# Reordering the last two head pairs, the residual sum and the router of a one-block transformer kernel

## Chip, cores and metric

The kernel runs on the 8 cores of one Trainium2 chip, with one sequence of the batch on each core; the cores exchange nothing. The metric is the device time of the slowest core in microseconds, as the median of several runs.

## What is computed

The input is 8 sequences of 512 tokens with 128 features. The block is pre-norm attention and a pre-norm mixture of experts, both with a residual:

```python
x = x + attention(layernorm(x))      # 16 heads of 64, softmax over 512 keys, W_out, b_out
x = x + experts(layernorm(x))        # a shared expert, and the best 2 of 8 by logits + beta

# experts(xt):
logits = xt @ gate_w.T
_, idx = top_k(logits + beta, 2)
c = zeros((B, 8)).at[rows, idx].add(sigmoid(logits[idx]))
h = silu(xt @ gate_proj) * (xt @ up_proj)          # for each expert, 256 wide
out = sum_e c[:, e] * (h_e @ down_proj_e) + shared_expert(xt)
```

## The kernel before

Everything is held on the chip. A fp32 operand of a product is split into a high part in the fast fp32 format of TensorE and a low part (the rest), and a product is three passes: high by high, high by low, low by high (`split3`). The high part is made by ScalarE, the low part by VectorE or GpSimd as a subtraction. The order of each engine's work is written out by hand, and the engines wait for each other by semaphores that count up.

**Attention** goes over 8 units u = 0 to 7, a pair of heads each (`LAST` = 7). A unit's work:

- `pe_max(u, j)`, four pieces j: rough scores, from which VectorE takes row maxima (`dve_max`). All four maxima are transposed (`pe_mt`, L386), made into a row (`dve_mr`, L761) and put by two DMAs (`put_m`) beside q as one more contraction row, so that the scores come out with the maximum taken off.
- `pe_scores(u, i)`, four pieces i = 2h + half (two heads h). Each waits until the bank's last piece was read. For u = 7 a piece holds half of the queries, in eight passes of 256 columns instead of four of 512.
- `act_exp(u, i)`: two activations of ScalarE, one into fp32 (`e32`, L697), one into fp16 (`prob`, L698). `p_low(u, i)`, L711, is the low part of prob: `e32` less `prob`, both in SBUF. GpSimd makes it, except for three (`LOW_VECTOR`: (6,3), (7,0) and (7,3)), which VectorE makes.
- `pe_pv(u, h)`: prob by values. `dve_norm(u, h)` divides by the sum (L769, L772); `pe_ot(u)` transposes o (L451); `act_oh` (L717) and `dve_ol` (L729) split it; `pe_y(u)` adds its output projection into `x_bank`.

A unit v = u + 1 has its maxima computed while unit u has its scores. `pe_y(0)` to `pe_y(3)` are kept for the tail, to fill it. In between GpSimd splits the expert weights (`expert_lo`, L273), which SyncE loads.

**The tail**: `pe_tail_pv` and `pe_tail_pv_last` are the values of unit 7, `pe_tail_ot(j)` its transposes, `act_oc(j)` (L724) copies them to `o_chan`. Two results leave it. Channel by token, `x_bank` holds the projection of the first seven units; VectorE adds the bias and the input to it in `dve_ya` (L782, into `yT`); GpSimd splits `o_chan` into `oT` (L1091, L1093), and a `split3` adds unit 7 for the residual of the end. Token by channel, `x2_bank` gets transposes of `yT` (L646), on which `pe_tail_x2(j)` adds unit 7 in plain fp32 (L621); of it VectorE and ScalarE make the second layernorm (L202 to L220), whose result is transposed (`ln_transpose`), copied (`xT_high`, L231 on ScalarE for the second half, `xT_high_vector`, L235 on VectorE for the first) and split (`xT_low`, L239). `keep_warm` are transposes into a free bank that nothing reads.

**The experts** n = 0 (shared) to 8, each in two halves k: `up_gate` and `up_value` (three passes each), `silu(n, k)` on ScalarE (L1269), `scaled(n, k)` and `product(n, k)` on VectorE (L1163, L1169), `h_high` on ScalarE (L966), `h_low` on GpSimd (L972), `down` (L944 to L946). The router runs on VectorE as a row of small steps behind the logits, L1135 to L1156, each of which waits for the one before: sum, largest eight, their index, two masks (`both`, `mask`), `cw` by mask, and the split of c into `c_pad`. TensorE transposes it (L935), VectorE copies it (L1178), and `bcast(n)` (L895) spreads expert n's weights over the partitions.

Of the kernel before, what the change touches and what calls it, by code (L numbers as in the profile page):

```python
# [18 lines left out]
P = 128  # L19
L = 512  # L20
D = 128
# [3 lines left out]
KT = L // P  # L25
# [14 lines left out]
def build_program():  # L40
# [15 lines left out]
    with ctx:  # L56
# [176 lines left out]
        def xT_high_vector(dve):  # L233
            dve.wait_ge(s_tr, 3)
            dve.tensor_copy(xT_hi[:, HALF[0]], xT_bank[2][:, 0:H]).then_inc(s_xv, 1)  # L235

        def xT_low(dve, g):
            dve.wait_ge(s_xv, 1) if g == 2 else dve.wait_ge(s_xh, min(g, 2) + 1)
            dve.tensor_tensor(xT_lo[:, HALF[g % 2]], xT_bank[g][:, 0:H],  # L239
                              xT_hi[:, HALF[g % 2]].bitcast(F32), ALU.subtract).then_inc(s_xl, 1)  # L240
# [319 lines left out]
        def pe_unit_last(pe):  # L560

            u, v = LAST - 1, LAST
            pe_max_early(pe, u, v)
            pe_max_second(pe, v)
            pe_scores(pe, u, 1)
            pe.wait_ge(s_mx, 4 * v + 1)
            pe_max(pe, v, 2)
            pe.wait_ge(s_mx, 4 * v + 2)
            pe_max(pe, v, 3)
            pe_scores(pe, u, 2)  # L570
            pe.wait_ge(s_mx, 4 * v + 3)
            pe_pv_first(pe, u - 1, 1)
            pe_pv(pe, u - 1, 1, range(KT)).then_inc(s_pv, 1)
            pe_mt(pe, v)
            pe_scores(pe, u, 3)
            pe_ot(pe, u - 1)
            pe_pv_first(pe, u, 0)
            pe_pv(pe, u, 0, range(KT)).then_inc(s_pv, 1)
            pe_scores(pe, v, 0)
            pe.wait_ge(s_wo, 2)  # L580
            pe_y(pe, KEPT)
# [33 lines left out]
        def pe_tail_x2(pe, j):  # L615

            pe.wait_ge(s_oc, j + 1)
            for i in range(HT):
                ts = slice((j * HT + i) * P, (j * HT + i + 1) * P)
                dst = x2_bank[j][:, i * D:(i + 1) * D]  # L620
                last = pe.matmul(dst, o_chan[:, ts], raw_wo[:, LAST], start=False, stop=(i == HT - 1))  # L621
            last.then_inc(s_x2, 1)

        def pe_tail(pe):

            pe_scores(pe, LAST, 1)
            pe.wait_ge(s_mr, LAST + 2)
            pe_pv_first(pe, LAST - 1, 1)
            pe_pv(pe, LAST - 1, 1, range(KT), k_bank).then_inc(s_pv, 1)
            pe_y(pe, LAST - 2)  # L630
            pe_scores(pe, LAST, 2)
            pe_ot(pe, LAST - 1)
            pe_scores(pe, LAST, 3)
            pe_y(pe, 0)
            pe_tail_pv(pe, 0, 0)
            pe_y(pe, 1)
            pe_tail_pv(pe, 0, 1)
            pe_y(pe, 2)
            pe_tail_pv(pe, 1, 0)
            pe_y(pe, 3)  # L640
            pe_y(pe, LAST - 1)
            pe_tail_pv_last(pe)
            pe_tail_ot(pe, 0)
            for t in range(KT):
                pe.wait_ge(s_ya, t // HT + 1)
                pe.matmul(x2_bank[t // HT][:, (t % HT) * D:(t % HT + 1) * D], yT[:, t * P:(t + 1) * P], ident[:, :],  # L646
                          is_transpose=True, start=(t % HT == 0), stop=False)
            pe_tail_ot(pe, 1)
            pe_tail_x2(pe, 0)
            pe_tail_x2(pe, 1)  # L650
            keep_warm(pe, quarter[2], 5)
            pe.wait_ge(s_osp, 2)
            split3(pe, x_bank[:, :], wo[:, LAST, 0], wo[:, LAST, 1], oT[:, 0], oT[:, 1], stop=False)
            ln_transpose(pe, 2)
            keep_warm(pe, quarter[2], 2)
            ln_transpose(pe, 3)
            keep_warm(pe, quarter[2], 6)

# [164 lines left out]
        def dve_unit_last(dve):  # L823

            u, v = LAST - 1, LAST
            for j in range(4):
                dve_max(dve, v, j)
            dve_mr(dve, v)
            dve_norm_head(dve, u - 1, 1)
            dve_norm_head(dve, u, 0)  # L830
            p_low(dve, u, 3)
            dve_ol(dve, u - 1)

# [3 lines left out]
        def dve_tail(dve):  # L837

            dve_norm_head(dve, LAST - 1, 1, k_bank)
            p_low(dve, LAST, 0)  # L840
            dve_tail_norm(dve, 0, 0)
            dve_ol(dve, LAST - 1)
            dve_tail_norm(dve, 0, 1)
            p_low(dve, LAST, 3)
            dve_tail_norm(dve, 1, 0)
            dve_ya(dve)
            dve_tail_norm(dve, 1, 1)
            for j in range(2):
                dve.wait_ge(s_x2, j + 1)
                ln_stats(dve, 2 + j)  # L850
                ln_aggr(dve, 2 + j)
            for j in range(2):
                ln_norm(dve, 2 + j)
            xT_high_vector(dve)
            for j in range(2):
                xT_low(dve, 2 + j)

# [56 lines left out]
        def up(pe, n):  # L914
# [8 lines left out]
            for k in range(MT):  # L923
                up_gate(pe, n, k).then_inc(m_g, 1)
                if k == 0 and n == 0:
                    logits(pe, 1).then_inc(s_lg, 1)
                if k == 1 and n == 1:
                    bcast(pe, 1)
                up_value(pe, n, k).then_inc(m_u, 1)
                if k == 0 and n == 1:  # L930

                    pe.wait_ge(s_rt, router_steps[0])
                    pe.wait_ge(s_cz, 1)
                    for t in range(KT):
                        last = pe.transpose(ct_bank[:, t * P:(t + 1) * P],  # L935
                                            c_pad[:, t].bitcast(F32), ident[:, :])
                    last.then_inc(s_ct, 1)

        def down_half(pe, n, k, bank, cols, start, stop):
# [60 lines left out]
        with nc.Block() as block:  # L1000
# [101 lines left out]
            def _(dve):  # L1102
# [29 lines left out]

                dve.wait_ge(s_gs, 3)
                dve.wait_ge(s_sg, 1)
                n = step(dve.tensor_tensor(zb, lg_bank, by_expert(gate[:, NE:]), ALU.add))  # L1135
                dve.wait_ge(s_rt, n)
                for t in range(KT):
                    n = step(dve.max(top[:, t, :], zb[:, t, :]))
                dve.wait_ge(s_rt, n)
                for t in range(KT):  # L1140
                    n = step(dve.max_index(idx[:, t, :], top[:, t, :], zb[:, t, :]))
                half = step(dve.tensor_scalar(cw, sig, 0.5, 0.5, ALU.mult, ALU.add))
                dve.wait_ge(s_rt, n)
                n = step(dve.tensor_copy(tmp, idx[:, :, :]))
                dve.wait_ge(s_rt, max(n, half))
                n = step(dve.tensor_tensor(both[:, :, :, :], iota8[:, :].unsqueeze(1).unsqueeze(1).to_broadcast([P, KT, 2, NE]),
                                           tmp[:, :, 0:2].unsqueeze(3).to_broadcast([P, KT, 2, NE]), ALU.is_equal))
                dve.wait_ge(s_rt, n)
                n = step(dve.tensor_tensor(mask, both[:, :, 0, :], both[:, :, 1, :], ALU.add))
                dve.wait_ge(s_rt, n)  # L1150
                n = step(dve.tensor_tensor(cw, cw, mask, ALU.mult))
                dve.wait_ge(s_rt, n)
                dve.wait_ge(s_cz, 1)
                n = step(dve.tensor_copy(c_hl[:, :, 0, :], cw))
                dve.wait_ge(s_rt, n)
                n = step(dve.tensor_tensor(c_hl[:, :, 1, :], cw, c_hl[:, :, 0, :].bitcast(F32), ALU.subtract))  # L1156
                router_steps.append(n)

                def scaled(n, k):
# [5 lines left out]
                def product(n, k):  # L1165
# [3 lines left out]
                    dve.tensor_tensor(hf[:, n % 2, k], u_bank[k], (sc if n > 0 else sl)[:, k], ALU.mult).then_inc(m_h, 1)  # L1169

                def late_low(i):
                    part = slice(i % 2 * (WE // 2), (i % 2 + 1) * (WE // 2))
                    expert_lo(dve, LATE[i // 2], part).then_inc(s_ev, 1)

                for k in range(MT):
                    product(0, k)
                dve.wait_ge(s_ct, 1)
# [24 lines left out]
            def _(act):  # L1202
# [31 lines left out]
                for u in range(1, LAST):  # L1234
# [7 lines left out]
                    act_exp(act, u, 3)  # L1242
                    act_oh(act, u - 1)
                    if u + 2 < NPAIR:
# [4 lines left out]

                act_exp(act, LAST, 0)  # L1250
                act_exp(act, LAST, 1)
                act_exp(act, LAST, 2)
                act_oh(act, LAST - 1)
                act_exp_last(act)
                for j in range(2):
                    act_oc(act, j)
                for j in range(2):
                    ln_rstd(act, 2 + j)
                act.preload_act_table_set("silu_and_others")
                xT_high(act, 3)  # L1260
                act.wait_ge(s_lg, 1)
# [25 lines left out]
            def _(pe):  # L1287
# [16 lines left out]
                logits(pe, 0)  # L1304
                pe.wait_ge(s_xl, 4)
                up(pe, 0)

                up(pe, 1)
                down(pe, 0)
                bcast(pe, 2)  # L1310
# [43 lines left out]
```

## Time and profile before

| | before |
|---|---|
| median of 3 runs | 171.03 us (170.85 to 171.03) |
| profiled run, its time | 171.12 us |
| its span on the slowest core | 169.3 us (other cores 167.0 to 169.3) |
| TensorE busy | 159.6 us, 94% |
| VectorE, ScalarE, GpSimd busy | 119.5, 118.7, 117.0 us |
| granted TensorE clock, mean | 0.997 to 1.000 |

The profile shows the slowest core, core 1. Its frame starts at the first instruction; attention ends near 119 us, the router near 128 us, and the experts run to the end. Between the span and the time of the run lie 1.8 us. A line of a timeline gives the start and the duration; an operation's end is their sum, and successive ones of one engine overlap a little. A product's first column leaves the array before its listed end, so that passes follow each other at 0.24 us for 512 columns and at 0.12 us for 256, though each is listed longer.

### The profile page before, as it was taken

The page shows a single profiled execution, that of the slowest core. Times are in us where ns is not written, and L with a number is a line of the kernel's source. Part 1 is how long each engine was busy: PE and PEld are TensorE (multiplying, and loading weights), DVE is VectorE, ACT ScalarE, POOL GpSimd, SP SyncE. Part 2 cuts the span into 40 slices and gives each one's busy share as a digit, 9 for nine tenths or more (in the row PEclk, how much of TensorE's full clock was granted, in tenths as well). Part 3 has the DMA queues.
Part 4 walks back from the last instruction along what each step waited for, and adds up shares of the span by engine and source line. Part 5 has one row for each costly group of instructions (what it writes and reads, how often), then busy time and mean ns, then how long its engine had stood idle before and what let it go on. Part 6 is the DMA issues. An engine that isn't in the chain of part 4 may idle for free.

```text
span 169.3 us, 3694 instructions; the slowest of 8 cores (167.0 to 169.3 us)
## 1 busy us (share of the span) xinstructions
PE 159.6 (94%) x1414; PEld 121.7 (72%) x1414; DVE 119.5 (71%) x207; ACT 118.7 (70%) x167; POOL 117.0 (69%) x83
## 2 busy tenths in 40 slices
PE   6798999899999999999999899999897999999993
PEld 6575677678668578668667488977685877777762
DVE  6527776668768766976877936555846999899674
ACT  3447797799988998989979976982635556465570
POOL 5109995996898999997997559793404456666662
PEclk9999999999999999999999999999999999999999
DMA  6890396493495595793893996200000000000001
GB/s 73 244 306 1 73 217 180 90 214 72 119 227 127 140 208 128 183 206 81 207 217 71 226 220 183 100 0 6 0 0 2 0 0 4 0 0 0 0 0 62
DMA packets 7489, 17.72 MB, mean 105 GB/s; under 512 B 1272, under 2 KB 2096, under 8 KB 7472
## 3 DMA queue, kind: packets, MB, share of 16 engines
q1 hardware_dynamic: 7472, 17.49, 43.0%
q8 instruction: 11, 0.18, 0.4%
q14 instruction: 6, 0.05, 0.1%
HBM read 6.18 MB, written 0.26 MB: 38 GB/s over the span
## 4 chain that ended last, share of the span: by engine, by line
PE 72%; DVE 9%; ACT 5%; SPq 4%; DMA 4%; issue 3%; POOL 2%; DVEq 0%; ACTq 0%
PE scores L420 8%; PE scores L421 6%; PE scores L186 5%; PE scores L188 5%; PE scores L187 5%; PE ox_bank L186 4%; PE ox_bank L432 3%; PE ox_bank L944 3%; PE ox_bank L376 3%; PE ox_bank L433 3%; PE ox_bank L434 3%; PE ox_bank L187 2%; PE ox_bank L188 2%; DMA xn<-x 2%; PE ox_bank L945 2%
## 5 line engine op out<-in xcount | busy, mean ns | idle before, releaser
L711 POOL TENSOR_TENSOR prob<-e,prob 128x1024 f16<-128x1024 f32 x29 | 62.1, 2145 | 13.4 <-ACT prob L698 13.0
L697 ACT ACTIVATE e<-scores 128x1024 f32<-128x1024 f32 x31 | 31.8, 1025 | 8.4 <-PE scores L421 4.5
L972 POOL TENSOR_TENSOR qk<-prob,qk 128x512 fp32r<-128x512 f32 x16 | 20.7, 1294 | 22.5 <-ACT qk L966 22.5
L698 ACT ACTIVATE prob<-scores 128x1024 f16<-128x1024 f32 x31 | 31.8, 1025 | 0.0
L420 PE MATMUL scores<-qk 128*128 128x512 f32 (+1 forms) x64 | 25.4, 405 | 0.2 <-DMA qk<-m_row 0.2
L421 PE MATMUL scores<-qk 65*128 65x512 f32 (+1 forms) x64 | 23.1, 369 | 0.0
L432 PE MATMUL ox_bank<-v_hl,prob 128*128 128x65 f16 x224 | 22.8, 193 | 0.2 <-DVE mx L750 0.2
L433 PE MATMUL ox_bank<-v_hl,prob 128*128 128x64 f16 x224 | 22.7, 195 | 0.0
L434 PE MATMUL ox_bank<-v_hl,prob 128*128 128x65 f16 x224 | 22.6, 192 | 0.0
L432 PEld LDWEIGHTS ox_bank<-v_hl,prob 128*128 128x128 f16 x224 | 20.5, 96 | 2.6 <-DVE mx L750 1.5
L750 DVE TENSOR_REDUCE mx<-ox_bank 128x2 f32<-128x1024 f32 x14 | 17.2, 1225 | 5.5 <-PE ox_bank L376 5.0
L433 PEld LDWEIGHTS ox_bank<-v_hl,prob 128*128 128x128 f16 x224 | 20.7, 97 | 0.1
L434 PEld LDWEIGHTS ox_bank<-v_hl,prob 128*128 128x128 f16 x224 | 20.8, 99 | 0.0
L1269 ACT ACTIVATE e<-scores 128x512 f32<-128x512 f32 x18 | 10.8, 598 | 12.6 <-PE scores L188 12.6
L750 DVE TENSOR_REDUCE mx<-qk_bank 128x2 f32<-128x1024 f32 x14 | 17.1, 1220 | 2.6 <-PE qk_bank L376 2.6
L420 PEld LDWEIGHTS scores<-qk 128*128 128x128 f32 x64 | 12.1, 189 | 6.6 <-issue 5.4
L186 PE MATMUL scores<-xT,w_exp 128*128 128x512 f32 x36 | 14.5, 402 | 0.8 <-DVE prob L1169 0.8
L188 PE MATMUL scores<-xT,w_exp 128*128 128x512 f32 x36 | 14.1, 391 | 0.0
L187 PE MATMUL scores<-xT,w_exp 128*128 128x512 f32 x36 | 14.1, 391 | 0.0
L1163 DVE TENSOR_TENSOR e<-qk_bank,e 128x512 f32<-128x512 f32 x16 | 11.0, 686 | 3.9 <-ACT e L1269 3.0
L421 PEld LDWEIGHTS scores<-qk 65*128 65x128 f32 x64 | 12.2, 190 | 1.2
L1169 DVE TENSOR_TENSOR prob<-scores,e 128x512 f32<-128x512 f32 x17 | 11.7, 691 | 1.4
(220 smaller groups left out, 386.0 us busy)
## 6 DMA issues: line engine op xcount, KB each, us to landing
qk<-nat SPq DMA_DIRECT2D x14, 384.0 KB, 4.0
qk<-nat SPq DMA_DIRECT2D x42, 128.0 KB, 3.9
raw<-experts SPq DMA_DIRECT2D x9, 384.0 KB, 3.6
raw<-wv SPq DMA_DIRECT2D x1, 512.0 KB, 6.2
raw<-wqk SPq DMA_DIRECT2D x1, 512.0 KB, 7.8
raw<-wo SPq DMA_DIRECT2D x1, 512.0 KB, 8.6
xn<-x SPq DMA_DIRECT2D x2, 128.0 KB, 3.2
raw<-wqk SPq DMA_DIRECT2D x1, 256.0 KB, 6.7
```

The costliest lines, as they stand in the source:

```text
L186: pe.matmul(out_ap, sta_hi, mov_hi, start=start, stop=False)
L187: pe.matmul(out_ap, sta_hi, mov_lo, start=False, stop=False)
L188: return pe.matmul(out_ap, sta_lo, mov_hi, start=False, stop=stop)
L420: pe.matmul(dst, k1[:, u % 2, h, ts], q1[:, u % 2, h, qs], start=True, stop=False)
L421: last = pe.matmul(dst, k2[0:R, u % 2, h, ts], q2[0:R, u % 2, h, qs], start=False, stop=True)
L432: pe.matmul(dst, hi, v[:, 0:HD + 1], start=(t == 0), stop=False)
L433: pe.matmul(dst[:, 0:HD], hi, v[:, HD + 1:], start=False, stop=False)
L434: last = pe.matmul(dst, lo, v[:, 0:HD + 1], start=False, stop=(t == KT - 1))
L697: act.activation(e32[:, i % 2, :], s_bank[i % 2][:, :], ACT.Exp, scale=SCALE)
L698: act.activation(prob_at(u, i, 0), by_tile(u, s_bank[i % 2][:, :]), ACT.Exp, scale=SCALE).then_inc(s_exp, 1)
L711: eng.tensor_tensor(prob_at(u, i, 1), by_tile(u, e32[:, i % 2, :]), prob_at(u, i, 0), ALU.subtract).then_inc(lows, 1)
L750: dve.reduce_max(out, max_pair(u, j)[:, :].rearrange("p (b k) -> p b k", b=2), AX.X).then_inc(s_mx, 1)
```

## The change

- `pe_unit_last` (units 6 and 7): scores(6,1) go ahead of the second maxima, scores(6,2) ahead of the last, and scores(6,3) ahead of the transpose of the maxima instead of behind it.
- ScalarE: oh(5) goes behind exp(7,0), oh(6) behind the last exp. VectorE: p_low(7,0) goes ahead of ol(5), and ol(6) and the norms of unit 7 are reordered.
- Tail: y(5) goes behind scores(7,2); the last values go ahead of y(0) to y(3) by one place each, and ahead of three projections; y(6) becomes the last of the row. The product of `o_chan` is put into `x2_bank` first and `yT` is added to it, through a plain product with the identity instead of a transpose. Two passes of the last projection go ahead of the normalised transposes, the third between them.
- Second layernorm: ScalarE copies the first half of xT, VectorE the second; the table load goes behind the copy.
- `up_first`: the second logits go between the two halves of the first gate product. VectorE does product(0,0) behind the largest eight and product(0,1) behind `both`; the transposes of c go behind gate(1,1), and bcast(1) behind value(1,1).

```diff
         def xT_high_vector(dve):
-            dve.wait_ge(s_tr, 3)
-            dve.tensor_copy(xT_hi[:, HALF[0]], xT_bank[2][:, 0:H]).then_inc(s_xv, 1)
+            dve.wait_ge(s_tr, 4)
+            dve.tensor_copy(xT_hi[:, HALF[1]], xT_bank[3][:, 0:H]).then_inc(s_xv, 1)
...
             pe_max_early(pe, u, v)
+            pe_scores(pe, u, 1)
             pe_max_second(pe, v)
-            pe_scores(pe, u, 1)
             pe.wait_ge(s_mx, 4 * v + 1)
             pe_max(pe, v, 2)
+            pe_scores(pe, u, 2)
             pe.wait_ge(s_mx, 4 * v + 2)
             pe_max(pe, v, 3)
-            pe_scores(pe, u, 2)
             pe.wait_ge(s_mx, 4 * v + 3)
             pe_pv_first(pe, u - 1, 1)
             pe_pv(pe, u - 1, 1, range(KT)).then_inc(s_pv, 1)
+            pe_scores(pe, u, 3)
             pe_mt(pe, v)
-            pe_scores(pe, u, 3)
             pe_ot(pe, u - 1)
...
-                last = pe.matmul(dst, o_chan[:, ts], raw_wo[:, LAST], start=False, stop=(i == HT - 1))
+                pe.matmul(dst, o_chan[:, ts], raw_wo[:, LAST], start=(i == 0), stop=False)
+            pe.wait_ge(s_ya, j + 1)
+            for i in range(HT):
+                ts = slice((j * HT + i) * P, (j * HT + i + 1) * P)
+                dst = x2_bank[j][:, i * D:(i + 1) * D]
+                last = pe.matmul(dst, yT[:, ts], ident[:, :], start=False, stop=(i == HT - 1))
             last.then_inc(s_x2, 1)
...
+            pe_scores(pe, LAST, 2)
             pe_y(pe, LAST - 2)
-            pe_scores(pe, LAST, 2)
+            pe_scores(pe, LAST, 3)
             pe_ot(pe, LAST - 1)
-            pe_scores(pe, LAST, 3)
+            pe_tail_pv(pe, 0, 0)
             pe_y(pe, 0)
-            pe_tail_pv(pe, 0, 0)
+            pe_tail_pv(pe, 0, 1)
             pe_y(pe, 1)
-            pe_tail_pv(pe, 0, 1)
+            pe_tail_pv(pe, 1, 0)
+            pe_tail_pv_last(pe)
             pe_y(pe, 2)
-            pe_tail_pv(pe, 1, 0)
+            pe_tail_ot(pe, 0)
             pe_y(pe, 3)
+            pe_tail_ot(pe, 1)
             pe_y(pe, LAST - 1)
-            pe_tail_pv_last(pe)
-            pe_tail_ot(pe, 0)
-            for t in range(KT):
-                pe.wait_ge(s_ya, t // HT + 1)
-                pe.matmul(x2_bank[t // HT][:, (t % HT) * D:(t % HT + 1) * D], yT[:, t * P:(t + 1) * P], ident[:, :],
-                          is_transpose=True, start=(t % HT == 0), stop=False)
-            pe_tail_ot(pe, 1)
-            pe_tail_x2(pe, 0)
-            pe_tail_x2(pe, 1)
-            keep_warm(pe, quarter[2], 5)
+            pe.wait_ge(s_ol, LAST)
+            for j in range(2):
+                pe_tail_x2(pe, j)
+            pe.wait_ge(s_osp, 1)
+            pe.matmul(x_bank[:, :], wo[:, LAST, 0], oT[:, 0], start=True, stop=False)
+            pe.matmul(x_bank[:, :], wo[:, LAST, 1], oT[:, 0], start=False, stop=False)
+            keep_warm(pe, quarter[2], 7)
+            ln_transpose(pe, 2)
             pe.wait_ge(s_osp, 2)
-            split3(pe, x_bank[:, :], wo[:, LAST, 0], wo[:, LAST, 1], oT[:, 0], oT[:, 1], stop=False)
-            ln_transpose(pe, 2)
-            keep_warm(pe, quarter[2], 2)
+            pe.matmul(x_bank[:, :], wo[:, LAST, 0], oT[:, 1], start=False, stop=False)
             ln_transpose(pe, 3)
-            keep_warm(pe, quarter[2], 6)
+            keep_warm(pe, quarter[2], 3)
...
             p_low(dve, u, 3)
+            p_low(dve, v, 0)
             dve_ol(dve, u - 1)
...
             dve_norm_head(dve, LAST - 1, 1, k_bank)
-            p_low(dve, LAST, 0)
             dve_tail_norm(dve, 0, 0)
+            p_low(dve, LAST, 3)
+            dve_tail_norm(dve, 0, 1)
+            dve_tail_norm(dve, 1, 0)
             dve_ol(dve, LAST - 1)
-            dve_tail_norm(dve, 0, 1)
-            p_low(dve, LAST, 3)
-            dve_tail_norm(dve, 1, 0)
+            dve_tail_norm(dve, 1, 1)
             dve_ya(dve)
-            dve_tail_norm(dve, 1, 1)
...
+            xT_low(dve, 2)
             xT_high_vector(dve)
-            for j in range(2):
-                xT_low(dve, 2 + j)
+            xT_low(dve, 3)
...
             for k in range(MT):
                 up_gate(pe, n, k).then_inc(m_g, 1)
-                if k == 0 and n == 0:
-                    logits(pe, 1).then_inc(s_lg, 1)
                 if k == 1 and n == 1:
-                    bcast(pe, 1)
-                up_value(pe, n, k).then_inc(m_u, 1)
-                if k == 0 and n == 1:
 
                     pe.wait_ge(s_rt, router_steps[0])
...
                     last.then_inc(s_ct, 1)
+                up_value(pe, n, k).then_inc(m_u, 1)
+
+        def up_first(pe):
+
+            wait_split(pe, 0)
+            up_gate(pe, 0, 0, HALF[0])
+            pe.wait_ge(s_xl, 4)
+            logits(pe, 1).then_inc(s_lg, 1)
+            up_gate(pe, 0, 0, HALF[1]).then_inc(m_g, 1)
+            up_value(pe, 0, 0).then_inc(m_u, 1)
+            up_gate(pe, 0, 1).then_inc(m_g, 1)
+            up_value(pe, 0, 1).then_inc(m_u, 1)
...
                 dve.wait_ge(s_rt, n)
+                product(0, 0)
                 for t in range(KT):
                     n = step(dve.max_index(idx[:, t, :], top[:, t, :], zb[:, t, :]))
...
+                product(0, 1)
                 dve.wait_ge(s_rt, n)
                 n = step(dve.tensor_tensor(mask, both[:, :, 0, :], both[:, :, 1, :], ALU.add))
...
-                for k in range(MT):
-                    product(0, k)
                 dve.wait_ge(s_ct, 1)
...
-                    act_oh(act, u - 1)
+                    if u < LAST - 1:
+                        act_oh(act, u - 1)
...
                 act_exp(act, LAST, 0)
+                act_oh(act, LAST - 2)
                 act_exp(act, LAST, 1)
                 act_exp(act, LAST, 2)
+                act_exp_last(act)
                 act_oh(act, LAST - 1)
-                act_exp_last(act)
...
+                xT_high(act, 2)
                 act.preload_act_table_set("silu_and_others")
-                xT_high(act, 3)
...
-                pe.wait_ge(s_xl, 4)
-                up(pe, 0)
-
+                up_first(pe)
                 up(pe, 1)
+                bcast(pe, 1)
                 down(pe, 0)
```

## Rows read from the trace of the kernel before

**Rows 1.** waits of TensorE from 88 to 130 us: in total, times, longest (us)

```profile
PE ox_bank L186 <- POOL oT L1093: 0.8, 1, 0.8
PE scores L186 <- DVE prob L1169: 0.8, 1, 0.8
```

**Rows 2.** the chain that ended last: start us, us, what

```profile
99.88 2.40 DMA qk<-m_row
```

**Rows 3.** timeline of TensorE: start, duration (us), engine, line, operation, out<-in

```profile
100.13 0.66 PE L451 MATMUL qk_bank<-ident,xn 128*128 128x128 f32 x4
...
102.42 0.36 PE L420 MATMUL scores<-qk 128*128 128x256 f32 x1 [0.16 <-DMA qk<-m_row]
...
107.37 0.28 PE L420 MATMUL scores<-qk 128*128 128x256 f32 x1
...
108.33 0.60 PE L451 MATMUL qk_bank<-ident,o_sb 128*128 128x128 f32 x4
...
116.86 0.38 PE L646 MATMUL qk_bank<-ident,yT 128*128 128x128 f32 x2
...
118.40 0.71 PE L621 MATMUL scores<-raw 128*128 128x128 f32 x4
```

**Rows 4.** timeline of VectorE from 99 to 123 us

```profile
99.25 0.28 DVE L761 TENSOR_SCALAR m_row<-qk_bank 8x128 fp32r<-8x128 f32 x1 [1.04 <-PE qk_bank L386]
...
102.51 0.42 DVE L772 TENSOR_TENSOR o_sb<-ox_bank,rec 128x256 f32<-128x256 f32 x1
103.02 1.43 DVE L711 TENSOR_TENSOR prob<-e,prob 128x1024 f16<-128x1024 f32 x1
105.13 0.75 DVE L729 SCALAR_TENSOR_TENSOR oT<-qk_bank,first_s,oT 128x512 fp32r<-128x512 f32 x1 [0.68 <-ACT oT L717]
...
107.36 1.67 DVE L711 TENSOR_TENSOR prob<-e,prob 128x1024 f16<-128x1024 f32 x1
...
116.06 0.88 DVE L782 SCALAR_TENSOR_TENSOR yT<-ox_bank,first_s,yT 128x256 f32<-128x256 f32 x2 [0.94 <-PE ox_bank L188]
...
119.15 0.49 DVE L202 BATCH_NORM_STATS2 stats<-scores 128x6 f32<-128x128 f32 x2
...
122.09 0.42 DVE L239 TENSOR_TENSOR xT<-scores,xT 128x256 fp32r<-128x256 f32 x1
```

**Rows 5.** timeline of GpSimd from 101 to 108 us

```profile
101.23 2.14 POOL L711 TENSOR_TENSOR prob<-e,prob 128x1024 f16<-128x1024 f32 x1 [1.70 <-ACT prob L698]
103.33 4.62 POOL L273 TENSOR_TENSOR w_exp<-raw,w_exp 128x768 fp32r<-128x768 f32 x2
```

**Rows 6.** timeline of ScalarE

```profile
105.90 1.02 ACT L698 ACTIVATE prob<-scores 128x1024 f16<-128x1024 f32 x1
...
120.51 1.28 ACT L1259 ACT_TABLE_LOAD   x1
...
134.70 0.62 ACT L966 ACTIVATE qk<-prob 128x512 fp32r<-128x512 f32 x1
```

**Rows 7.** timeline of TensorE from 124 to 137 us

```profile
124.67 0.48 PE L186 MATMUL scores<-xT,w_exp 128*128 128x512 f32 x1
...
129.26 0.60 PE L935 MATMUL ox_bank<-ident,wv_s 128*128 128x128 f32 x4
...
130.73 0.47 PE L895 MATMUL qk_bank<-nat 128*128 128x512 f32 x1 [0.17 <-DVE nat L1178]
...
136.75 0.50 PE L944 MATMUL ox_bank<-qk,w_exp 128*128 128x512 f32 x1
```

**Rows 8.** timeline of VectorE, end of the router and a later product

```profile
127.61 0.19 DVE L1156 TENSOR_TENSOR wv_s<-route,wv_s 128x32 fp32r<-128x32 f32 x1
...
133.50 0.69 DVE L1169 TENSOR_TENSOR prob<-scores,e 128x512 f32<-128x512 f32 x1
```

**Rows 9.** timeline of GpSimd, one low half of an expert

```profile
135.40 1.30 POOL L972 TENSOR_TENSOR qk<-prob,qk 128x512 fp32r<-128x512 f32 x1 [0.57 <-ACT qk L966]
```

**Rows 10.** groups of the page: xcount, busy us, mean ns, idle before

```profile
L1269 ACT ACTIVATE e<-scores 128x512 f32<-128x512 f32 x18 | 10.8, 598 | 12.6 <-PE scores L188 12.6
```

More of the change, by code:

```diff
@@ L233, in xT_high_vector @@
         def xT_high_vector(dve):
-            dve.wait_ge(s_tr, 3)
-            dve.tensor_copy(xT_hi[:, HALF[0]], xT_bank[2][:, 0:H]).then_inc(s_xv, 1)
+            dve.wait_ge(s_tr, 4)
+            dve.tensor_copy(xT_hi[:, HALF[1]], xT_bank[3][:, 0:H]).then_inc(s_xv, 1)
         def xT_low(dve, g):
-            dve.wait_ge(s_xv, 1) if g == 2 else dve.wait_ge(s_xh, min(g, 2) + 1)
+            dve.wait_ge(s_xv, 1) if g == 3 else dve.wait_ge(s_xh, g + 1)
             dve.tensor_tensor(xT_lo[:, HALF[g % 2]], xT_bank[g][:, 0:H],
@@ L1131, in by_expert, with scaled, product @@
                     return t.unsqueeze(1).to_broadcast([P, KT, NE])
+                def scaled(n, k):
+                    dve.wait_ge(m_silu, MT * n + k + 1)
+                    dve.wait_ge(m_cb, n)
+                    wait(dve, m_h, MT * (n - 1) + k + 1 if n > 1 else 0)
+                    dve.tensor_tensor(sc[:, k], c_bank[n % 2], sl[:, k], ALU.mult).then_inc(m_sc, 1)
+                def product(n, k):
+                    dve.wait_ge(m_u, MT * n + k + 1)
+                    dve.wait_ge(m_sc, MT * (n - 1) + k + 1) if n > 0 else dve.wait_ge(m_silu, k + 1)
+                    wait_h_low(dve, n - 2, k)
+                    dve.tensor_tensor(hf[:, n % 2, k], u_bank[k], (sc if n > 0 else sl)[:, k], ALU.mult).then_inc(m_h, 1)
                 dve.wait_ge(s_gs, 3)
@@ L1157, in _ @@
                 router_steps.append(n)
-                def scaled(n, k):
-                    dve.wait_ge(m_silu, MT * n + k + 1)
-                    dve.wait_ge(m_cb, n)
-                    wait(dve, m_h, MT * (n - 1) + k + 1 if n > 1 else 0)
-                    dve.tensor_tensor(sc[:, k], c_bank[n % 2], sl[:, k], ALU.mult).then_inc(m_sc, 1)
-                def product(n, k):
-                    dve.wait_ge(m_u, MT * n + k + 1)
-                    dve.wait_ge(m_sc, MT * (n - 1) + k + 1) if n > 0 else dve.wait_ge(m_silu, k + 1)
-                    wait_h_low(dve, n - 2, k)
-                    dve.tensor_tensor(hf[:, n % 2, k], u_bank[k], (sc if n > 0 else sl)[:, k], ALU.mult).then_inc(m_h, 1)
                 def late_low(i):
```

## The prediction

> **What bounds the kernel now.** I read the waits of TensorE first: the reader is to see that in the stretch the change touches it hardly waits at all. Two waits of 0.8 us stand out [rows 1]: the last projection waits for GpSimd's split of oT, and an `up` value product waits until VectorE, busy with the router, has done the first product. So an edit must shorten either TensorE's queue or one of these two chains. Then I read the chain that ended last: it goes through the DMA of the row-maxima line [rows 2]. The timelines give the times of each engine's queue around it [rows 3, 4], and GpSimd's and ScalarE's beside them [rows 5, 6]. For the router and the first experts I read the same views [rows 7 to 9] and the page's group of the silus [rows 10]. All times are of the slowest core's frame; its run took 171.12 us, 0.09 over the median of 171.03.
>
> **Step 1, unit 6: the transpose of the maxima goes behind scores(6,3).** Those scores take about 1.0 us (the other form of them, the same columns, runs from 107.37 to 108.33 [rows 3]). VectorE's m_row, which ran at 99.25 right behind the transpose [rows 4], comes 1.0 later; VectorE is in order, so norm(5,1) behind it and the transposes ot(5) at 100.13, which wait for that norm, come 1.0 later too, and TensorE, with scores(6,3) already spent, idles there. The two DMAs of m_row are issued at 100.56 instead of 99.88 (SyncE was busy until then, which hides 0.3), and land 2.40 later, at 103.0. pv(6,0) also ends at 103.1. So scores(7,0) start at 103.1 to 103.2 instead of 102.42: +0.7. The other edit of this unit, scores between the maxima, costs nothing: maxima 1 starts some 0.3 later, but pv(5,1) waits for maxima 2 on VectorE as before, and mt has 1 us of slack now.
>
> **Step 2, who has the port.** The rows show that a VectorE subtraction with both inputs in SBUF never runs beside one of GpSimd. p_low(6,3) began at 103.02 and took 1.43, p_low(7,0) at 107.36 and took 1.67 [rows 4]; GpSimd's work ended at 103.37 before the first and at 107.95 before the second [rows 5]. Both end 1.08 us after GpSimd's end (104.45 and 109.03). In the other direction, GpSimd's two expert splits took 4.62 from 103.33: 1.1 of waiting for p_low(6,3), then 3.5, or 1.75 each. The Trainium skill, "SBUF — State Buffer", section "Who interferes with whom", says it as a rule: a VectorE instruction with two SBUF inputs and a GpSimd one that reads SBUF exclude each other for the whole instruction, and issue order decides. By that rule the trace agrees, and the change loses; were the port shared, the sum would be that of the rival "no exclusion" below.
>
> Now the order flips. norm(6,0), at 102.51 for 0.42 [rows 4], moves 1.0 with pv(6,0), so p_low(6,3) asks at 103.9; GpSimd, free at 103.37, has started its first split, and keeps the port until 105.1. p_low(6,3) ends at 106.2 (before 104.45), pv(6,1) starts at 106.3 (before 105.1). The second split runs 106.2 to 107.95. p_low(7,0) now stands ahead of norm(6,1) and ol(5). exp(7,0) is no longer behind oh(5): it starts once scores(7,0) are done at 104.35 and, as two activations of 1.02 [rows 6] that overlap by 0.1, ends at 106.3. But p_low(7,0) asks after the second split has begun, so it again ends at 109.03, and ol(5) of 0.75 behind it at 109.7 (before it ran at 105.13 [rows 4]). y(5), which now stands behind scores(7,2), starts at 109.8 and ends at 110.55; TensorE has idled 1.0 there (scores(7,2) end near 108.8). Before, the same two pieces were done at 108.33 [rows 3]. **+2.2.** What the move of oh(5) gives ScalarE (exp(7,0) should be 0.6 earlier) is not on this path: exp(7,1) starts at 106.8 as before.
>
> **Step 3, the tail.** From 108.33 to 116.86 [rows 3] TensorE worked without a gap: 8.53. After it does the same pieces in another order plus the second transposes (0.22): every low half and norm they need is ready before it arrives (the tightest, p_low(7,3), by some 0.4). y(6) starts no longer ahead of the last values but ends the row: 110.55 + 8.53 + 0.22 = 119.3, its result at 119.5. The two sums of yT, 0.88 for both [rows 4], follow: first half at 119.95. x2 now is four fp32 passes for the residual product (the row's x4, 0.12 apart, 0.77 from release to result [rows 3]), and yT through a plain product with the identity, four passes again instead of two. The raw product of the first half hides in front of ya; yT of the first and all eight passes of the second do not: 0.6 + 8 x 0.12 + 0.16, so the last statistics start at 121.7 instead of 119.15. **+2.55 so far** (bounds of the plain product of yT: 2 passes a half, as the transposes had, which takes 0.5 off, or 4, as the raw product has; I take 4, since both are fp32).
>
> **Step 4, normalisation to logits.** Before, 119.15 to the end of the low half at 122.51 [rows 4] was 3.36, since the transposes stood behind a product that waited for GpSimd [rows 1]. After, two of the three products and the transposes go in front of that wait: 1.39 to the normalised tiles, 0.4 transposes, 0.38 copy, 0.42 low half, hand-overs: 2.65, **-0.7**. Half of the first gate product between the logits saves 0.33: of the 2.16 from 122.51 to 124.67 [rows 7] 1.83 stay. So G, the start of the product behind the last logits, comes at 126.2 (+1.5). The table load of 1.28 [rows 6], now behind the copy, is hidden: the tanh comes 1.5 later than the copy. The keep-warm products (7, 0, 3 for 5, 2, 6) fill idle time only.
>
> **Step 5, the router.** Without exclusion: product(0,0) waits for its value (G + 1.35), delays the index search by 0.9, product(0,1) another 0.6, and the router would end at G + 4.54 (before 127.80 [rows 8], G + 3.13), just as gate(1,1) ends (G + 4.65). That trades well: TensorE runs gate(1,0), value(1,0) and gate(1,1) meanwhile, and the wait of [rows 1] for product(0,0) is gone. But product(0,0) also lets ScalarE and GpSimd start. It ends at G + 2.04; ScalarE is on silu(0,1) until G + 2.6 (0.60 each [rows 10]), then makes the high half (0.62 [rows 6]), and GpSimd the low half from G + 3.23 to 4.53 and that of k = 1 right behind it to 5.94 (1.30 each [rows 9]). Four of the router's last steps, mask, cw by mask, and c's low half among them, have two SBUF inputs. Before, GpSimd had nothing to do there. Now mask (due at 3.68) waits to 4.53, the low half of c at least to 5.94: the router ends at G + 6.0, or 6.45 if GpSimd's second piece gets in ahead of cw as well. Small steps beside GpSimd have no row: the bounds are no wait (G + 4.54) and these; I take G + 6.0, since all the rows' longer pairs waited. From the router's end to bcast(1) are 0.06 + 1.47 (129.26 to 130.73 [rows 7]): G + 7.5 = 133.7, **+3.0**.
>
> **Step 6, what is given back.** value(1,1), 0.7, now stands ahead of bcast(1), so down(1,1) could come at +5.3 us after it instead of 6.02 (136.75 - 130.73 [rows 7]). Its low half decides: product(1,1) ends at 134.19 [rows 8], the high half waited until 134.70 [rows 6] for a silu that TensorE made late, GpSimd ended at 136.70 [rows 9]. Without that wait it is 5.55: **-0.47**. From there TensorE is the bound with the same work.
>
> **Sum:** +3.0 - 0.5 = +2.5 us: 173.6 for the profiled run, 173.5 for the median.
>
> **The rivals.** *Likeliest, both port waits:* 173.5, own range 172.7 to 174.2 (the router's second wait +0.45, the yT passes -0.5, a tenth or two at each hand-over); 0.50. *Only the first*, if small router steps slip in beside GpSimd: step 5 ends at G + 6.12, the sum is +1.0 to +1.1, 172.1; for it, their streams are a hundredth of a microsecond; against it, every row with a long pair waited; 0.16. *Only the router*, if p_low(6,3) wins the port, which needs norm(6,0) before 103.3, 0.6 earlier than I have it: y(5) starts at 108.6, +1.4, 172.4; 0.08. *No exclusion, the change does what it says:* step 2 gives y(5) at 108.6 and step 5 G + 6.12: 1.1 and 1.4 less than the sum, -0.1 (171.0); it decides as soon as GpSimd's reads leave VectorE's durations at 1.1; against it, the two p_low rows; 0.13, split over same and a small gain. *The clock:* TensorE's pauses of 1.0, 1.0 and 1.4 us (none above 0.8 before) let its granted clock fall: passes cost twice as much for a stretch of 2 to 3 us, 175 to 176; 0.05. The rest, 0.08, is a gain that I don't see in the tail.
>
> A measurement of this kernel tells 0.2% (0.34 us) from no change. Faster: 0.05 of the fourth and 0.07 of the unseen gain, 0.12. Same: the other 0.08 of the fourth. Slower: the rest, 0.80. Leaving out the fast cases and the clock, the range is 171.5 to 174.3.
>
> **What would show it.** m_row near 100.3 and a gap of 1 us ahead of ot(5); p_low(6,3) of 2.3 us, from 103.9; y(5) behind a gap of 1 us; last statistics near 121.7; mask or cw of the router stretched to 0.5 us or more with GpSimd's low halves beside them; ct behind a gap of 1.4. If the stretched steps are missing, step 2 or 5 is wrong; if the tail has a gap that I don't list, step 3 is.

## The result and the profile after

The changed kernel took 173.92 us (median of 4 runs, 173.36 to 174.07) against 170.94 (4 runs, 169.56 to 171.03): 1.017 times, 95% interval 1.0129 to 1.0212. A second set beside other kernels gave 173.96 and 1.0195 (1.0149 to 1.0241). The forecast was 173.5, slower. That it is slower is clear of noise in both sets; whether it is 2% slower they leave open.

In the profile after, the slowest core is core 7; its span is 172.3 us (+2.9), its run 174.07. Its first maxima of unit 7 start at 93.64, before at 93.56; differences below are taken from that point, since the cores differ by up to 2 us in when their input arrives. TensorE's waits from 88 to 142 us (in total, times, longest), where [rows 1] had 0.8 and 0.8:

```profile
PE ox_bank L934 <- DVE wv_s L1181: 1.7, 1, 1.7
PE qk_bank L451 <- DVE xn L776: 0.9, 1, 0.9
PE ox_bank L186 <- DVE oT L733: 0.7, 1, 0.7
PE ox_bank L432 <- DVE mx L754: 0.6, 1, 0.6
PE qk_bank L432 <- DVE prob L715: 0.4, 1, 0.4
```

Both waits of before are gone; in their place are one of 1.7 for the router's end (L1181 is the low half of c), 0.9 for norm(5,1) behind the late transpose, 0.7 for ol(5), and 0.4 for p_low(6,3). The 0.6 for the maxima costs nothing: before, scores(6,2) stood there, and pv(5,1) behind it starts at 97.55 for 97.45. "The port" is short for the exclusion of step 2: a VectorE instruction with both inputs in SBUF and a GpSimd instruction that reads SBUF do not run at the same time. The waits of 1.7, 0.7 and 0.4 come from the two places where GpSimd holds it. VectorE there (start, duration; L715 is p_low, L1174 mask, L1176 cw by mask):

```profile
100.37 0.28 DVE L765 TENSOR_SCALAR m_row<-qk_bank 8x128 fp32r<-8x128 f32 x1 [1.74 <-PE qk_bank L386]
...
103.98 2.36 DVE L715 TENSOR_TENSOR prob<-e,prob 128x1024 f16<-128x1024 f32 x1
...
106.45 2.66 DVE L715 TENSOR_TENSOR prob<-e,prob 128x1024 f16<-128x1024 f32 x1
109.03 0.74 DVE L733 SCALAR_TENSOR_TENSOR oT<-qk_bank,first_s,oT 128x512 fp32r<-128x512 f32 x1
...
113.77 2.11 DVE L715 TENSOR_TENSOR prob<-e,prob 128x1024 f16<-128x1024 f32 x1 [0.29 <-ACT e L709]
...
121.56 0.50 DVE L202 BATCH_NORM_STATS2 stats<-scores 128x6 f32<-128x128 f32 x2
...
129.08 0.68 DVE L1154 TENSOR_TENSOR prob<-scores,e 128x512 f32<-128x512 f32 x1
129.68 0.93 DVE L1174 TENSOR_TENSOR route<-both 128x32 f32<-128x32 f32 x1
130.64 1.29 DVE L1176 TENSOR_TENSOR route<-route 128x32 f32<-128x32 f32 x1
131.96 0.18 DVE L1179 CAST wv_s<-route 128x32 fp32r<-128x32 f32 x1
132.18 0.19 DVE L1181 TENSOR_TENSOR wv_s<-route,wv_s 128x32 fp32r<-128x32 f32 x1
```

and GpSimd (L273 an expert split, L1098 a copy of `sel`, L983 a low half of an expert):

```profile
103.42 1.84 POOL L273 TENSOR_TENSOR w_exp<-raw,w_exp 128x768 fp32r<-128x768 f32 x1
...
105.23 2.80 POOL L273 TENSOR_TENSOR w_exp<-raw,w_exp 128x768 fp32r<-128x768 f32 x1
...
113.75 1.04 POOL L1098 CAST nat<-sel 128x1024 fp32r<-128x1024 f32 x1
...
129.25 1.30 POOL L983 TENSOR_TENSOR qk<-prob,qk 128x512 fp32r<-128x512 f32 x1 [7.83 <-ACT qk L977]
...
130.62 1.26 POOL L983 TENSOR_TENSOR qk<-prob,qk 128x512 fp32r<-128x512 f32 x1
...
136.76 1.30 POOL L983 TENSOR_TENSOR qk<-prob,qk 128x512 fp32r<-128x512 f32 x1 [4.88 <-ACT qk L977]
...
138.15 1.47 POOL L983 TENSOR_TENSOR qk<-prob,qk 128x512 fp32r<-128x512 f32 x1
```

Read the ends. The first split ends at 105.26 and p_low(6,3) at 106.34, 1.08 later, as in [rows 4, 5]; the second at 108.03 and p_low(7,0) at 109.11, 1.08 again. Mask asks at 129.68, GpSimd's low half ends at 130.55, mask at 130.61; the next ends at 131.88, cw by mask at 131.93. So a step of 32 columns waits for the whole of GpSimd's instruction, just as one of 1024 does; what it takes after that end is 0.05 to 0.06 where the long one takes 1.08. Alone, a p_low takes 1.21 and such a small step 0.19 (experiments 3 and 4). Product(0,1) at 129.08, one of whose inputs is in PSUM, runs beside a low half and takes its usual 0.68. The port is also lost in the tail: p_low(7,3) takes 2.11 because the copy of L1098 started 0.02 ahead of it. That costs nothing: on cores 0, 4, 5 and 6 it takes 1.23, and their last statistics are as late, within 0.05. TensorE's landmarks, as [rows 3, 7] have them for before:

```profile
103.22 0.36 PE L420 MATMUL scores<-qk 128*128 128x256 f32 x1
...
109.83 0.50 PE L186 MATMUL ox_bank<-oT,wo_s 128*128 128x512 f32 x1 [0.67 <-DVE oT L733]
...
126.05 0.37 PE L186 MATMUL scores<-xT,w_exp 128*128 128x256 f32 x1
...
132.42 0.66 PE L934 MATMUL ox_bank<-ident,wv_s 128*128 128x128 f32 x4 [1.68 <-DVE wv_s L1181]
...
133.96 0.47 PE L899 MATMUL qk_bank<-nat 128*128 128x512 f32 x1 [0.18 <-DVE nat L1189]
...
139.68 0.50 PE L955 MATMUL ox_bank<-qk,w_exp 128*128 128x512 f32 x1 [0.23 <-POOL qk L983]
```

Lateness against before at each: scores(7,0) +0.7, last statistics +2.3, G (the product behind the last logits) +1.3, bcast(1) +3.15, down(1,1) +2.85, end +2.8.

### The profile page after: what moved, and what is told of

It reads as the page before. It is cut to its first block, busy times and chain, and to the rows that moved or that the text cites. A ratio compares the mean times of both kernels' runs of the same rounds, so it can differ in the third digit from the quotient of the medians.

```text
span 172.3 us, 3702 instructions; the slowest of 8 cores (169.8 to 172.3 us)
## 1 busy us (share of the span) xinstructions
PE 160.4 (93%) x1418; PEld 122.4 (71%) x1418; DVE 123.8 (72%) x207; ACT 119.0 (69%) x167; POOL 116.3 (67%) x83
## 4 chain that ended last, share of the span: by engine, by line
PE 72%; DVE 15%; issue 4%; ACT 4%; DMA 2%; POOL 1%; SPq 0%; DVEq 0%; ACTq 0%
PE scores L420 7%; PE scores L421 6%; PE scores L188 4%; PE scores L186 4%; PE scores L187 4%; PE ox_bank L432 4%; PE ox_bank L433 3%; PE ox_bank L434 3%; PE ox_bank L186 3%; PE ox_bank L376 3%; DVE mx L754 3%; PE ox_bank L955 3%; PE qk_bank L376 2%; DMA xn<-x 2%; PE ox_bank L188 2%
## 5 line engine op out<-in xcount | busy, mean ns | idle before, releaser
L715 POOL TENSOR_TENSOR prob<-e,prob 128x1024 f16<-128x1024 f32 x29 | 62.0, 2145 | 13.5 <-ACT prob L702 12.9
L983 POOL TENSOR_TENSOR qk<-prob,qk 128x512 fp32r<-128x512 f32 x16 | 20.9, 1306 | 24.1 <-ACT qk L977 24.0
L186 PE MATMUL scores<-xT,w_exp 128*128 128x512 f32 (+1 forms) x37 | 14.5, 391 | 0.0
L188 PE MATMUL scores<-xT,w_exp 128*128 128x512 f32 (+1 forms) x37 | 14.2, 384 | 0.0
L187 PE MATMUL scores<-xT,w_exp 128*128 128x512 f32 (+1 forms) x37 | 14.2, 384 | 0.0
L977 ACT ACTIVATE qk<-prob 128x512 fp32r<-128x512 f32 x16 | 10.0, 626 | 5.7 <-DVE prob L1154 5.6
```

Source lines behind the costliest of these rows:

```text
L186: pe.matmul(out_ap, sta_hi, mov_hi, start=start, stop=False)
L187: pe.matmul(out_ap, sta_hi, mov_lo, start=False, stop=False)
L188: return pe.matmul(out_ap, sta_lo, mov_hi, start=False, stop=stop)
L715: eng.tensor_tensor(prob_at(u, i, 1), by_tile(u, e32[:, i % 2, :]), prob_at(u, i, 0), ALU.subtract).then_inc(lows, 1)
```

## The experiments

"At +x" is the time from the first maxima of unit 7, which makes cores comparable. A ratio is to the kernel before, which ran beside each. An end is that of the slowest core's span.

**1. `mt_back`**, the transpose alone put back.

```diff
-            pe_scores(pe, u, 3)
             pe_mt(pe, v)
+            pe_scores(pe, u, 3)
             pe_ot(pe, u - 1)
```

> The changed kernel with one line put back: the transpose of the maxima of unit 7 ahead of scores(6,3). Port theory: m_row comes 1.1 us earlier, p_low(6,3) asks near 103.1 while GpSimd still has p_low(6,2), so it is first in line and ends near 104.5 instead of 106.3; p_low(7,0) goes between the two expert splits and ends near 107.3 instead of 109.1; y(5) starts near 108.1 instead of 109.8. The time falls by 1.7 us, from 173.9 to 172.2. Rival (the late transpose costs only what its DMA is late): scores(7,0) come 0.5 to 0.7 earlier and the time falls by as much, to 173.3; the durations of the two p_low stay.

172.16 us, ratio 1.0075 (1.0038 to 1.0111). VectorE's two p_low:

```profile
102.80 1.43 DVE L715 TENSOR_TENSOR prob<-e,prob 128x1024 f16<-128x1024 f32 x1
105.34 1.67 DVE L715 TENSOR_TENSOR prob<-e,prob 128x1024 f16<-128x1024 f32 x1 [1.11 <-ACT prob L702]
```

Both get the port in between GpSimd's pieces; the end comes 1.60 earlier (+77.02 for +78.62). That is more than the 0.7 of the DMA, and near the 1.7 of the port theory.

**2. `before_mt`**, the same line moved in the kernel before.

```diff
+            pe_scores(pe, u, 3)
             pe_mt(pe, v)
-            pe_scores(pe, u, 3)
             pe_ot(pe, u - 1)
```

> The kernel before with one line moved: the transpose of the maxima of unit 7 behind scores(6,3). Port theory: p_low(6,3) asks at 103.9, after GpSimd has begun its split, and ends near 106.2 instead of 104.45; pv(6,1) starts 1.2 later; ol(5) was ready ahead of p_low(7,0) in this order, so nothing is added behind it: 1.2 us slower, 172.0. Rival (the line costs what its DMA is late): 0.7 us slower, p_low(6,3) of 1.2 to 1.4.

172.01 us, ratio 1.0077 (1.0036 to 1.0118), end at +76.97 against +75.78: +1.2. p_low(6,3):

```profile
103.51 2.38 DVE L711 TENSOR_TENSOR prob<-e,prob 128x1024 f16<-128x1024 f32 x1
```

**3. `splits_late`**, the port freed, the order kept.

```diff
-                    if u == LAST - 1:
-                        expert_lo(pool, u - 2).then_inc(s_el, 1)
-                    if u != LAST - 2:
+                    if u < LAST - 2:
                         expert_lo(pool, u - 1).then_inc(s_el, 1)
                 for i in (1, 2):
                     p_low(pool, LAST, i)
+                for n in (LAST - 3, LAST - 2):
+                    expert_lo(pool, n).then_inc(s_el, 1)
```

> The changed kernel, in which GpSimd makes its last two expert splits behind p_low(7,2) instead of ahead of p_low(7,1). TensorE, VectorE and ScalarE keep their orders, the late transpose too. Port theory: p_low(6,3) and p_low(7,0) take 1.1 to 1.2 each instead of 5.1 together, although m_row is as late as before; y(5) starts near 108.5 instead of 109.8, the time falls by 1.3 us to 172.6, if p_low(7,3), which now meets a split, is ready before TensorE comes to it. Rival (the lateness comes from the order of TensorE and VectorE alone): the two p_low are as long or start as late, and the time stays at 173.9.

173.44 us, ratio 1.0143 (1.0073 to 1.0214). The three p_low of VectorE:

```profile
102.25 1.21 DVE L715 TENSOR_TENSOR prob<-e,prob 128x1024 f16<-128x1024 f32 x1
104.71 1.22 DVE L715 TENSOR_TENSOR prob<-e,prob 128x1024 f16<-128x1024 f32 x1 [1.25 <-ACT prob L702]
...
111.38 2.91 DVE L715 TENSOR_TENSOR prob<-e,prob 128x1024 f16<-128x1024 f32 x1 [1.09 <-ACT e L709]
```

With m_row as late as in the change, the first two take 1.2: the port, not the order, made them long. But the third asked at 111.38, the moment a split began, and lost; TensorE waited 1.0 for it, and the last statistics come at +27.85 instead of +27.92:

```profile
111.38 4.61 POOL L273 TENSOR_TENSOR w_exp<-raw,w_exp 128x768 fp32r<-128x768 f32 x2
```

The gain turned into the same wait one piece later; my 1.3 was a miss.

**4. `low_waits`**, one wait more.

```diff
+                pool.wait_ge(s_rt, 16)
                 for n in range(NEXP - 1):
                     for k in range(MT):
                         h_low(pool, n, k)
```

> The changed kernel with a wait more: GpSimd starts no low half of an expert until the router has ended. Nothing is taken away. Port theory: mask, cw by mask and the low half of c take 0.19 each instead of 0.93, 1.29 and 0.19, the router ends 1.8 us earlier, near the first column of gate(1,1)'s end; the low halves of the shared expert come 1.4 later and are ready as down(0) needs them, or 0.2 late; the time falls by 1.6 us, to 172.3. Rival (the steps are long because they wait for the products between them, or for a semaphore): they stay long, and a wait more makes it 0 to 1 us slower.

172.14 us, ratio 1.0083 (1.0046 to 1.012). The router's last steps:

```profile
129.09 0.18 DVE L1175 TENSOR_TENSOR route<-both 128x32 f32<-128x32 f32 x1
129.31 0.19 DVE L1177 TENSOR_TENSOR route<-route 128x32 f32<-128x32 f32 x1
```

Both take 0.2 where they took 0.93 and 1.29. Bcast(1) comes 1.8 earlier, the end (+76.80) too, and the wait ahead of the transposes of c is gone. From G to bcast(1) 6.06, the 6.12 of my sum without exclusion.

**5. `one_wait`**, the wait ahead of the second low half only (`if n == 0 and k == 1`).

> The changed kernel with the wait for the router's end ahead of the second low half alone, so that GpSimd makes the low half of product(0,0) beside the router and that of product(0,1) behind it. Port theory: mask still takes 0.9 us, cw by mask takes 0.19 instead of 1.29, the router ends 1.1 earlier than in the changed kernel; but the second low half comes late for down(0,1): the time is 0.7 to 1.1 less than 173.9. Rival (the steps lengthen each other): mask is short too, or neither is.

171.53 us, ratio 1.007 (1.0035 to 1.0105).

```profile
129.61 0.94 DVE L1176 TENSOR_TENSOR route<-both 128x32 f32<-128x32 f32 x1
130.58 0.19 DVE L1178 TENSOR_TENSOR route<-route 128x32 f32<-128x32 f32 x1
```

Each low half lengthens the one step that meets it; the router ends 1.1 earlier, and so does the end (+77.52). That 1.1 is the price of the second alone.

**6. `router_back`**, both products behind the router.

```diff
-                product(0, 0)
...
-                product(0, 1)
...
                 router_steps.append(n)
+                for k in range(MT):
+                    product(0, k)
```

> The changed kernel with product(0,0) and product(0,1) put back behind the whole router on VectorE; TensorE's order stays. GpSimd has no low half to make while the router runs, so its steps are short again. But value(1,0) waits for product(0,0) as it did before the change, some 0.7 us. From the last logits to bcast(1) I expect 6.7 us instead of 7.9: the time falls by 1.2 us, to 172.7. Rival (the interleaved products as such are what is worth something, the port costs little): the time rises by up to 0.5 us.

172.52 us, ratio 1.0114 (1.0051 to 1.0177); bcast(1) at +39.15 (6.7 from G), end at +77.46, 1.2 earlier. The products keep their old place, so GpSimd has nothing to do beside the router.

**7. `mt_and_wait`**, edits 1 and 4.

> Both single edits at once: the transpose of the maxima ahead of scores(6,3), and GpSimd's low halves behind the router. Port theory: the two prices are in stretches that follow each other, so they add: 173.9 - 1.6 - 1.5 = 170.8, a ratio to the kernel before of 0.998 to 1.000; what is left of the change is then worth nothing that can be told. Rival (both edits take away the same loss): 172.1.

169.87 us, ratio 0.9952 (0.9922 to 0.9983): faster than before. The gains add (1.60 and 1.82 off +78.62 is +75.20; the eight cores have +75.06 to +75.45), to some 0.6 under the cores of before (+75.66 to +75.98). The ratio came out 0.5 to 0.8 us lower than forecast. I had put the wait at 1.5 and it is worth 1.82, which is 0.3 of that; the rest is open.

**8. `three_fixes`**, edits 1 and 4, and one of VectorE's expert splits moved.

```diff
                     product(n, 0)
+                    if n == 2:
+                        late_low(0)
                     scaled(n, 1)
...
-                    if n <= 2 * len(LATE):
+                    if 1 < n <= 2 * len(LATE):
                         late_low(n - 1)
```

> The kernel with both edits, and a third: VectorE's first late expert split (384 columns) moves from behind product(1,1) to behind product(2,0). In the changed kernel it took the port between GpSimd's low halves of product(1,0) and (1,1), whose pair lasted 2.87 instead of 2.6. Port theory: the pair lasts 2.6 again, down(1,1) comes 0.2 to 0.3 earlier after bcast(1), the time falls by 0.2 to 0.3 against the kernel with two edits, to 170.5. Rival (TensorE is not bound there): no change.

169.83 us, ratio 0.9959 (0.9927 to 0.9991). From bcast(1) to down(1,1) 5.56 on the cores, for 5.73: that wait was the port too. The time didn't move, and one core shows why it needn't: seven end at +74.89 to +75.10, core 7 at +76.65. Its two p_low and GpSimd's splits:

```profile
100.70 1.42 DVE L715 TENSOR_TENSOR prob<-e,prob 128x1024 f16<-128x1024 f32 x1
103.80 2.90 DVE L715 TENSOR_TENSOR prob<-e,prob 128x1024 f16<-128x1024 f32 x1 [1.68 <-ACT prob L702]
```

```profile
100.99 4.62 POOL L273 TENSOR_TENSOR w_exp<-raw,w_exp 128x768 fp32r<-128x768 f32 x2
```

On the 23 other core profiles of experiments 1, 7 and 8, p_low(7,0) asks at +11.89 to +12.35, while the first split runs, and takes 1.3 to 1.8; here it asks at +12.60, and the second has the port. A quarter of a microsecond decides over 1.7. The late start comes from a DMA queue: SyncE issues m_row's DMAs on core 7 at 98.02, which is +6.82, on core 5 at +6.31, and TensorE waits for them:

```profile
100.59 0.36 PE L420 MATMUL scores<-qk 128*128 128x256 f32 x1 [0.66 <-DMA qk<-m_row]
```

**9. `split_in_gap`**, the same with one of the two splits moved ahead of p_low(6,2).

```diff
+                        if i == 2 and u == LAST - 1:
+                            expert_lo(pool, u - 2).then_inc(s_el, 1)
...
-                    if u == LAST - 1:
-                        expert_lo(pool, u - 2).then_inc(s_el, 1)
```

> The kernel with three edits, and GpSimd's split of expert 4 ahead of p_low(6,2), where it idles 2 us. With two splits in a row, p_low(7,0) either asked ahead of the end of the first (1.3 to 1.8 us) or, on 1 of 24 core profiles of the mended kernels, at 12.60 from the last maxima's start, when the second had begun (2.9 us, and the core 1.7 us later). Port theory: only one split is left, p_low(6,3) and p_low(7,0) take at most 1.8 on every core, no core is 1.7 late; the time is that of the others, 169.8, or 0.1 to 0.3 less. Rival (the split in the gap holds up p_low(6,2)): exp(7,0) comes later and the time rises by up to 0.3.

169.79 us, ratio 0.9924 (0.9891 to 0.9957). No p_low over 1.80 on eight cores, ends at +74.80 to +75.17, none late. GpSimd starts only one split there, so p_low(7,0) has no second one to lose to; that no core is late is eight cores' word beside 1 of 24. The time is that of experiment 8.

**10. `sum_order`**, experiment 9 with both raw products ahead of both sums (the wait for `s_ya` and the products of yT in a second loop over j).

> The same, with both raw products of unit 7 ahead of both sums of yT, where the change has raw, sum, raw, sum. My step 3 says that the last statistics hang on the fp32 passes behind the sums of yT: four of the twelve or so go into TensorE's wait for the first sum, so the first statistics come 0.2 later and the last 0.3 earlier, the time falls by 0.3. Rival (the four passes of a product with the identity cost no more than two transposes): nothing to gain, 0 to 0.1.

169.50 us, ratio 0.9921 (0.9892 to 0.995). Last statistics of its slowest core and of experiment 9's:

```profile
117.96 0.47 DVE L202 BATCH_NORM_STATS2 stats<-scores 128x6 f32<-128x128 f32 x2
119.36 0.49 DVE L202 BATCH_NORM_STATS2 stats<-scores 128x6 f32<-128x128 f32 x2
```

These are +25.98 and +26.13: half of the 0.3, in the right place. The times of 9 and 10 can't be told apart; both are 0.8% under the kernel before, the best versions here.

**11. `warm_pause`** (`keep_warm(pe, qv_bank, 14)` ahead of the wait for the router) and **12. `after_again`**, the change itself.

> The changed kernel with 14 transposes into a free bank in TensorE's pause ahead of the transposes of c, about 1.5 of its 1.7 us; they replace nothing and delay nothing. Clock theory: on the cores where the granted clock fell behind that pause (2 of 8 in the changed kernel's profile, down(1,1) 1.2 us later than on the others), it stays up; down(1,1) comes 5.7 us after bcast(1) on all eight, and the time, which the slowest core sets, falls by 0.3 to 1.0 us to 173.2, with router and bcast(1) where they were. Rival (the clock falls for something else, as the load of all cores): one or two cores still show it, and the time stays at 173.9.

> The changed kernel as it is, beside the others on one chip: 173.9, 1.7% over the kernel before. In each profile the two long p_low, the two long router steps, and a lower clock behind the router's pause on some cores, not always the same.

The reason for these stands in the change's own profile, cores 4 and 5 (the eleventh column is TensorE's granted clock):

```profile
core 4: us, PE busy (x) PEld busy (x) DVE busy (x) ACT busy (x) POOL busy (x), PEclk, DMA share, GB/s
...
130.00:134.00 4.00, 3.48 (x13) 2.54 (x14) 2.25 (x5) 0.03 (x1) 0.00 (x0) 0.76 0.00 0
134.00:138.00 4.00, 4.00 (x16) 3.24 (x15) 3.44 (x6) 2.10 (x4) 1.83 (x2) 0.82 0.00 0
```

```profile
core 5: us, PE busy (x) PEld busy (x) DVE busy (x) ACT busy (x) POOL busy (x), PEclk, DMA share, GB/s
...
130.00:134.00 4.00, 2.14 (x11) 1.44 (x11) 2.43 (x6) 1.33 (x2) 1.26 (x1) 1.00 0.01 2
134.00:138.00 4.00, 4.00 (x19) 3.30 (x18) 3.79 (x6) 2.32 (x4) 1.72 (x2) 1.00 0.00 0
```

Behind the 1.7 us pause core 4's bcast(1) takes 0.61 (core 5's 0.47), its passes 0.63 for 0.39: the 1.2 GHz level, mixed with full clock in each stretch. Its down(1,1) is at +47.22 instead of +46.03, its end at +80.06. That happened to 7 of 32 cores in the four kernels with the pause of 1.7 (the change twice, experiments 1 and 3), and to none of 72 in the nine kernels without it. `warm_pause` had none of 8.

Eight cores are few, but the mean granted clock of every core is known for every run, and it is 0.990 for a core that fell. By that sign 29 of 192 cores fell in the runs of the four kernels with the pause (7 of 48 in `after_again`), and none of 48 in `warm_pause` beside it; of 608 cores of the eight other changed kernels one lies as low (0.988). Seven falls that by chance all lie on one side of two equal sets are about 1 in 80, so it is the pause that lets the clock fall, and filling it keeps it up. What that is worth in time stays open: 173.61 us, ratio 1.0145 (1.0098 to 1.0192), beside 173.96 and 1.0195, with intervals that overlap.

## Why the prediction was right, and where its terms were off

Direction and both mechanisms held, and the size came out near: 173.5 for 173.92, and the profiled run +2.5 for +2.95. By step:

1. *The late transpose.* m_row +1.0, scores(7,0) +0.7, as in the sum. They start right behind pv(6,0), without a wait for the DMA; the sum had both end together.
2. *The port.* p_low(6,3) of 2.36 from 103.9, y(5) at 109.75 in the frame of before, forecast 109.8; +2.2. TensorE's idle time is 0.7 ahead of it and 0.4 ahead of pv(6,1), where I had 1.0 in one place. Experiments 1 and 2 give the line its price in both kernels (1.60 and 1.2; larger in the change, I take it, because p_low(7,0) stands ahead of ol(5) there); experiment 3 shows that the port makes the durations.
3. *The tail* was off: +2.33 for +2.55. y(6) came 0.2 earlier than my sum of pieces. The plain product of yT is four passes a half, as taken; experiment 10 moved what hangs on them by 0.15. That p_low(7,3) would lose the port to GpSimd's copy was not in the sum, and cost nothing.
4. *Normalisation and half gate.* 1.0 given back, as forecast (0.7 + 0.33).
5. *The router* was mis-sized: it ended at G + 6.3, not 6.0. cw by mask lost the port to the second low half, the bound of 6.45 that I didn't take. bcast(1) +3.15 for +3.0. Experiment 4 takes this whole step away with a wait.
6. *Given back* was mis-sized: 0.3 for 0.47, since a third place has the same conflict. VectorE's expert split slipped in between two low halves, and the second took 1.47. Experiment 8 gives it back.

Behind down(1,1) nothing is added: VectorE's last operation starts at 169.64 for 166.72, which is +2.84. The rest of the +2.95 is the input, which came 0.08 later on this core. So the closeness is in part luck: the router ran 0.3 over and step 6 gave back 0.17 less, and the tail's 0.2 the other way hid a part of that.

The rival with the clock, to which I gave 0.05, did occur, as an addition on single cores and not instead: 1.2 us on each, and the slowest core sets the time. In the profiled run it did not set it. Experiment 7 takes away what the rival without exclusion supposed absent, and with it the late transpose: 0.6 faster than before on the cores, where that rival had 0.1.

## What to carry to other kernels

Before moving a two-input SBUF step of VectorE, write down what GpSimd holds at that moment: one that arrives just behind GpSimd's start waits for all of it, however small it is. A product made early is only early for those who wait for it; here it also woke a GpSimd piece that stopped the router, and one wait more on GpSimd made the kernel 1% faster. Check all cores: a race for the port, or for the clock, may be won on seven and lost on the one that sets the time.

## What the runs showed that I had not expected

The port race has an edge of 0.25 us (asks at +12.35 and +12.60, 1.3 and 2.9 us), narrow enough that cores of one run fall on both sides. And with TensorE idle for 1.7 us behind a dense stretch, the granted clock fell on 7 of 32 cores. Without that pause it fell on none of 72; their longest pauses in this stretch were 0.9 us, but for one core of experiment 8 that idled 1.44 and kept its clock. Experiment 8 also shows where such an edge is crossed: a queue of SyncE that issued one DMA 0.5 us later.
